# A gated cross-attention and expert kernel: another home order for its weights, and another order of a chunk's steps

## The chip, the cores and the metric

The kernel runs on one core of one Trainium2 chip. The metric is the device time of one execution in microseconds (us), the median of several runs. TensorE does the matmuls, VectorE (DVE), ScalarE (ACT) and GpSimd (POOL) the elementwise work, and SyncE (SP) issues nearly all DMAs, in order, waiting for each one's conditions before it goes to the next.

## The reference, cut to what matters

```
x: (2, 2048, 512)   ctx: (2, 154, 512)   16 heads of 64, MLP 2048, 8 experts of width 2048, top 256 tokens each
xa = layernorm(x)
q  = l2norm_heads(layernorm(xa) @ wq);  k = l2norm_heads(layernorm(ctx) @ wk);  v = layernorm(ctx) @ wv
h  = xa + (q @ k^T @ v) @ wo + bo                     # no softmax: linear, so k^T v is made once per batch
x  = x + tanh(g1) * (h + gelu(layernorm(h) @ w1 + b1) @ w2 + b2)
z  = layernorm(x);  S = softmax(z @ Wg^T)
per batch and expert e: I, G = top_k(S[:, e], 256)
    out[I] += G * (gelu(z[I] @ W1[e] + b1[e]) @ W2[e] + b2[e])
x  = x + tanh(g2) * out
```

## The kernel before, in words

Every f32 operand of a large product is split into two fp16 parts, high and low: ACT writes the high part (a scaled copy) and DVE the low part (what is left). Each product is three fp16 passes (high-high, high-low, low-high). So each weight that arrives by DMA costs one ACT copy and one DVE subtraction before TensorE can use it.

**Prologue** (`FRONT`, `prologue_schedule`). Context keys and values, the folded matrices W (letters `m`, `W`), and the attention of chunk 0.

**Phases 0 to 7, the dense MLP.** The 4096 tokens are 8 chunks of 4 tiles of 128. Phase g runs the MLP of chunk g: 16 hidden blocks `hidden(g, s)` (12 matmuls into `ph`, L1711) and 16 `down(g, s)` (12 matmuls into `py`, L1746), each with a gelu and a copy on ACT (L1091, L1100) and a split on DVE (L1532) between. A phase has 32 slots: even slots issue a hidden block, odd slots a down. `phase_events(g)` puts the other work into the slots; each engine goes through the same list in the same order and executes its own part of each event. Beside chunk g's MLP, chunk g+1's attention is made, tile by tile (j = 0..3):
- `r`, `u`: row statistics of x, and `pair_stats` for two tiles (18 small DVE operations in a chain, L1234 to L1242).
- `N`, `Q`: DVE normalises (L1253, L1248); POOL scales and shifts (L884, L886; L890).
- `a`: ACT copies the high part (L1057), DVE makes the low part (L1293), SP turns both by a DMA transpose into `xT` (L783).
- `B`, `C`: two products with wq (24 matmuls from `xT`); ACT squares them, DVE sums the squares (L1188) and normalises the heads (up to L1197).
- `d`: ACT copy (L1062), DVE low part (L1299), DMA transpose into `qT` in `sb_qreg` (L790).
- `F`: 24 matmuls from `sb_qreg`, then DVE adds the attention (L1262) and takes the norm; POOL the affine steps (L896 to L900); `g`: high and low parts, transposed into `xnT` for the next phase.
- `Y`, `y`, `Z`, `e`, `L`: the norm of the chunk before (g-1) (`y_deviations` begins at L1320), its parts (L1077, L1310), its store to `z_scratch` and its transpose, and the router's logits (L1802).

In phase 0 the dense weights w1, w2 still arrive: 32 pieces of 256 KB through a ring of `DENSE_RING = 3` buffers (`load_dense`), two of them converted at the end of each odd slot (`dense_hi` L1008, `dense_lo` L1172). The first 6 are converted in the prologue.

**Phases 8 to 18, the experts.** `ITEMS` lists them: six half items of 256 tokens (experts 0, 1, 2 and batch 0 or 1), then five full items of 512 tokens. Tokens are gathered by POOL and transposed by SP (`T`). A "group" is 512 KB each of W1 and W2 for two hidden blocks; its four conversions (two on ACT: L1111, L1115; two on DVE: L1537, L1540) run as one event `v`. `conversions()` writes down order, home and slot of each group. Homes before: w1/w2's own space (expert 0, "None") and a ring of `MW_RING = 4` buffers in `sb_wq_wp`; raw groups land in two buffers in `sb_wp`. The threshold search for the top 256 (`kc`, `k`: an 8-step search, L1360 and a matmul L1813; `pt` L1809) and the lists of chosen tokens (`O`, `M`, L1433) run in slots too: for batch 0 in phases 5 to 7, for batch 1 in phases 8 to 11.

Of the kernel before, what the change touches and what calls it, by code (L numbers as in the profile page):

```python
# [107 lines left out]
def conversions():  # L108


    order = [(1, 0, 0), (1, 1, 1), (0, 0, None), (0, 1, None), (0, 2, None), (1, 2, 2), (0, 3, None), (1, 3, 3)]
    order += [(0, m, None) for m in range(4, GROUPS)]
    at = {(DENSE - 1, s): [n] for n, s in enumerate((1, 3, 5, 8, 12, 14, 17, 19, 21, 25, 29))}
    at[DENSE, 3] = [11]
    use = {(DENSE + i, m): order.index((0, m, None)) for i in (0, 4) for m in range(GROUPS)}
    use.update({(DENSE + 1, m): order.index((1, m, m)) for m in range(4)})
    ring = 4

    def load(e, m, g, slot, *used):
        nonlocal ring  # L120
        order.append((e, m, ring))
        at.setdefault((g, slot), []).append(len(order) - 1)
        ring += 1
# [3 lines left out]
    for m in range(4, 8):  # L127
        load(1, m, DENSE + 1, (5, 9, 13, 17)[m - 4], 1)
    for m in range(8):
        load(2, m, DENSE + (1 if m < 3 else 2), (21, 25, 29, 1, 5, 9, 13, 17)[m], 2, *((3,) if m >= 4 else ()))  # L130
# [1828 lines left out]
```

## Time and profile before

| | us |
|---|---|
| median of 3 runs (lowest, highest) | 1923.58 (1921.94, 1926.44) |
| profiled execution, its own time | 1933.89 |
| its span, first to last instruction | 1930.7 |
| TensorE busy | 1795.1 (93%) |
| DVE busy | 1272.4 (66%) |
| ACT busy | 679.2 (35%) |
| POOL busy | 426.8 (22%) |

The busy time is the union of an engine's instructions. A granted clock of 1.00 is 2.4 GHz, and a stretch at the other level, 1.2 GHz, pulls a window's mean below 1.00; matmuls in such a stretch take twice as long and still count as busy. Phases begin, in this execution, at 172.6 (phase 0), 325.6, 456.9, 586.6, 716.2, 845.9, 982.9, 1119.7 (phase 7), 1207.6 (phase 8, first expert item), 1261.7, 1311.0, 1362.9, 1405.7, 1450.0, 1495.7 us; from there four full items follow up to the end.

### The profile page before, as it was taken

The page shows a single profiled execution, that of the slowest core. Times are in us where ns is not written, and L with a number is a line of the kernel's source. Part 1 is how long each engine was busy: PE and PEld are TensorE (multiplying, and loading weights), DVE is VectorE, ACT ScalarE, POOL GpSimd, SP SyncE. Part 2 cuts the span into 40 slices and gives each one's busy share as a digit, 9 for nine tenths or more (in the row PEclk, how much of TensorE's full clock was granted, in tenths as well). Part 3 has the DMA queues.
Part 4 walks back from the last instruction along what each step waited for, and adds up shares of the span by engine and source line. Part 5 has one row for each costly group of instructions (what it writes and reads, how often), then busy time and mean ns, then how long its engine had stood idle before and what let it go on. Part 6 is the DMA issues. An engine that isn't in the chain of part 4 may idle for free.

```text
span 1930.7 us, 25498 instructions
## 1 busy us (share of the span) xinstructions
PE 1795.1 (93%) x9460; PEld 875.0 (45%) x9460; DVE 1272.4 (66%) x2961; ACT 679.2 (35%) x1035; POOL 426.8 (22%) x319
## 2 busy tenths in 40 slices
PE   4877899999999999998999999889999999999997
PEld 2343333444444444444443444556666444444443
DVE  7777767776777768767787777578546454545342
ACT  3113333222222222232222245445545444444442
POOL 3222221322322323223222201011211211303021
PEclk9889999999999999999999999999999999999999
DMA  5202243322334332333222257446655555555451
GB/s 202 81 11 95 65 108 82 64 57 55 71 71 110 69 74 43 72 61 68 58 54 56 61 169 207 121 129 194 158 132 143 155 125 152 142 131 157 110 136 22
DMA packets 284504, 196.63 MB, mean 102 GB/s; under 512 B 191378, under 2 KB 238626, under 8 KB 284126
## 3 DMA queue, kind: packets, MB, share of 16 engines
q1 hardware_dynamic: 277214, 178.23, 34.9%
q0 software_dynamic: 7168, 16.78, 4.6%
q8 instruction: 75, 1.23, 0.3%
q14 instruction: 47, 0.39, 0.1%
HBM read 121.57 MB, written 27.26 MB: 77 GB/s over the span
## 4 chain that ended last, share of the span: by engine, by line
PE 61%; DVE 26%; DMA 5%; ACT 3%; issue 3%; POOL 1%; SPq 1%; POOLq 0%; ACTq 0%; DVEq 0%
PE ph L1711 24%; PE py L1746 24%; PE pa L1711 10%; DVE sb_hreg L1532 3%; DMA sb_qreg<-sb_wp 2%; DVE sb_wp L1299 2%; DVE sb_nwt L1159 2%; DVE sb_nwt L1157 2%; DVE sb_nwt L1188 1%; DVE sb_qreg L1197 1%; DVE sb_nwt L1161 1%; DMA sb_xT<-sb_wp 1%; DVE sb_qb_xh L1248 1%; ACT sb_hreg L1100 1%; PE py L1711 1%
## 5 line engine op out<-in xcount | busy, mean ns | idle before, releaser
L1532 DVE SCALAR_TENSOR_TENSOR sb_hreg<-sb_hreg 128x512 f16<-128x512 f32 (+1 forms) x304 | 218.4, 719 | 389.0 <-ACT sb_hreg L1100 388.4
L1711 PE MATMUL ph<-sb_arena,sb_w 128*128 128x512 f16 (+1 forms) x1920 | 403.5, 361 | 11.0 <-DVE sb_w L1172 9.3
L1746 PE MATMUL py<-sb_w,sb_hreg 128*128 128x512 f16 x1728 | 400.6, 381 | 7.6 <-DVE sb_hreg L1532 7.5
L1746 PE MATMUL py<-sb_wq_wp,sb_hreg 128*128 128x512 f16 x1320 | 309.0, 380 | 12.5 <-DVE sb_hreg L1532 12.5
L1711 PE MATMUL ph<-sb_arena,sb_wq_wp 128*128 128x512 f16 (+1 forms) x1728 | 315.6, 334 | 0.0
L1711 PEld LDWEIGHTS ph<-sb_arena,sb_w 128*128 128x128 f16 x1920 | 187.2, 98 | 202.9 <-issue 13.4
L1746 PEld LDWEIGHTS py<-sb_w,sb_hreg 128*128 128x128 f16 x1728 | 166.8, 98 | 205.0 <-DVE sb_hreg L1532 12.1
L1095 ACT ACTIVATE sb_hreg<-ph,sb_b1m 128x256 f32<-128x256 f32 (+1 forms) x176 | 100.1, 569 | 375.3 <-PE ph L1711 375.3
L1711 PEld LDWEIGHTS ph<-sb_arena,sb_wq_wp 128*128 128x128 f16 x1728 | 169.7, 98 | 135.3 <-issue 0.8
L1711 PE MATMUL pa<-sb_wq_wp,sb_xT 128*128 128x512 f16 x768 | 181.0, 394 | 19.9 <-DMA sb_xT<-sb_wp 12.9
L1746 PEld LDWEIGHTS py<-sb_wq_wp,sb_hreg 128*128 128x128 f16 x1320 | 127.1, 98 | 159.1 <-DVE sb_hreg L1532 18.0
L1091 ACT ACTIVATE sb_hreg<-ph,sb_b1d 128x512 f32<-128x512 f32 x128 | 87.5, 683 | 280.7 <-PE ph L1711 280.5
L1100 ACT ACTIVATE sb_hreg<-sb_hreg 128x512 f16<-128x512 f32 (+1 forms) x304 | 170.9, 562 | 9.7
L1711 PE MATMUL pa<-sb_wq_wp,sb_qreg 128*128 128x512 f16 x672 | 151.3, 382 | 19.6 <-DMA sb_qreg<-sb_wp 14.9
L945 POOL DMA_INDIRECT out_dram<-sb_arena,sb_rows_out x32 | 52.6, 1644 | 505.1 <-DVE sb_arena L1557 499.0
L1711 PEld LDWEIGHTS pa<-sb_wq_wp,sb_xT 128*128 128x128 f16 x768 | 76.6, 101 | 120.5 <-issue 27.6
L1040 ACT ACTIVATE sb_sq<-pa 128x512 f32<-128x512 f32 x64 | 38.2, 597 | 260.1 <-PE pa L1711 175.2
L896 POOL TENSOR_TENSOR sb_arena<-sb_arena,sb_rows 128x512 f32<-128x512 f32 x32 | 40.5, 1266 | 376.8 <-DVE sb_arena L1266 376.8
L884 POOL TENSOR_TENSOR sb_qb_xh<-sb_qb_xh,sb_rows 128x512 f32<-128x512 f32 x32 | 60.2, 1880 | 241.6 <-DVE sb_qb_xh L1253 241.6
L1711 PEld LDWEIGHTS pa<-sb_wq_wp,sb_qreg 128*128 128x128 f16 x672 | 65.0, 98 | 103.9 <-issue 17.6
L1537 DVE SCALAR_TENSOR_TENSOR sb_wq_wp<-sb_wp,sb_wq_wp 128x1024 f16<-128x1024 f32 x68 | 83.0, 1220 | 13.8 <-ACT sb_wq_wp L1111 13.8
L1540 DVE SCALAR_TENSOR_TENSOR sb_wq_wp<-sb_wp,sb_wq_wp 128x1024 f16<-128x1024 f32 x68 | 82.7, 1217 | 0.0
(234 smaller groups left out, 1783.7 us busy)
## 6 DMA issues: line engine op xcount, KB each, us to landing
sb_wp<-in_L_ffn_W_dram SPq DMA_DIRECT2D x152, 512.0 KB, 4.4
sb_xin<-in_x_dram SPq DMA_DIRECT2D x32, 256.0 KB, 2.8
out_dram<-sb_arena SPq DMA_DIRECT2D x32, 256.0 KB, 2.2
...
```

Of the source, the lines that this page charges most:

```text
L884: ch(pool.tensor_tensor(xh, xh, g1r, ALU.mult))
L896: pool.tensor_tensor(a, a, tb2r, ALU.add).then_inc(acc_ready, 1)
L945: pool.indirect_dma_start(out=out_rows[:, :], out_offset=bass.IndirectOffsetOnAxis(ap=rows_out[:, e, at:at + 1], axis=0), in_=y, in_offset ...
L1091: act.activation(gf[:, s % 2, :], ph[:, s % 2, :], ACT.Gelu, bias=b1d[:, s:s + 1], scale=QK_BACK).then_inc(gelu_done, 1)
L1095: act.activation(gf[:, s % 2, 0:N], ph[:, s % 2, 0:N], ACT.Gelu_apprx_tanh, bias=bias, scale=QK_BACK).then_inc(gelu_done, 1)
L1100: act.activation(hT[:, s % 2, 0, 0:N], gf[:, s % 2, 0:N], ACT.Copy, scale=HS).then_inc(h_high, 1)
L1157: ch(TT(w, y, y, ALU.mult))
L1532: STT(hT[:, i, 1, 0:N], gf[:, i, 0:N], HS, hT[:, i, 0, 0:N], ALU.mult, ALU.subtract).then_inc(h_split, 1)
L1537: STT(lo, raw_up(n), WS, hi, ALU.mult, ALU.subtract).then_inc(mw_lo, 1)
L1540: STT(lo, raw_down(n), WS, hi, ALU.mult, ALU.subtract).then_inc(mw_lo, 1)
L1711: x = mm(out, lhs(a, k), rhs(b, k), start=(k == 0 and i == 0), stop=(k == n - 1 and i == 2))
L1746: x = mm(py[:, q, :], hT[:, s % 2, a, j * P:(j + 1) * P], w_of(b), start=(s == 0 and i == 0), stop=(s == FT - 1 and i == 2))
```

## The change

1. Dense weights: the ring has 4 buffers, and 8 of the 32 pieces land once in the 8 tiles of `wo_raw`, space in the arena that is free after the last W of each; one piece is converted in each slot of phase 0, ahead of the slot's other events (before: two at the end of each odd slot). The store of `WP1` is cut in three, the first part right after W9. `add_attention` of chunk 1 and `turn_xn(1, 0)` wait until the pieces in their space are converted.
2. Chunk slots: the first tile's `N`, `Q` and `a` of chunk 1 move into the prologue; `a` of tile 1 goes from slot 6 to 5 and ahead of `y_deviations`; `u` (`pair_stats`) for tiles 2 and 3 goes from slot 1 to 7; `d` of tiles 1 and 2 one slot earlier, and `N`, `Q` of the next tile behind it.
3. The last chunk's `Z` in phase 8: its own high-copy event `h`, two more buffers for its parts in `QREG`, the transpose ahead of the store, and L, the softmax and the search some slots later.
4. Expert groups: up and down halves are events of their own, each with a slot; more homes (`x` in the arena, `z` over z, zT and sq, `q` in `QREG`, and the ring of four, and w1/w2's eight), three groups of expert 1 converted already in phase 8, and one of the four groups of expert 2 that were loaded twice is kept (75 groups, not 76).

```diff
-DENSE_RING = 3
+DENSE_RING = 4
-         "D3 E3 m3 f2 w0 W8 W9 F3 G2 w1 f3 W10 W11 W12 W13 W14 W15 G3 w2 w3 w4 w5 r2 r3")
+         "D3 E3 m3 f2 w0 W8 W9 F3 G2 w1 f3 W10 W11 W12 W13 W14 W15 G3 n0 w2 w3 w4 w5 a0 r2 r3")
...
+    g = DENSE - 1
+    for n, (e, m) in enumerate(((1, 0), (1, 1), (0, 0), (0, 1), (0, 2), (1, 2), (0, 3), (1, 3), (0, 4), (0, 5), (0, 6))):
+        group(e, m, ("r", m) if e else ("w", m), (1,) if e else (0, 4), g, (1, 3, 5, 8, 12, 14, 17, 19, 21, 25, 29)[n])
+    g = DENSE
+    group(0, 7, ("w", 7), (0, 4), g, 10, 13)
+    group(1, 4, ("x", 0), (1,), g, 15, 17)
+    group(1, 5, ("z", 0), (1,), g, 20, 21)
+    group(1, 6, ("q", 0), (1,), g, 32, 33)
+    g = DENSE + 1
+    group(1, 7, ("r", 0), (1,), g, 4, 8)
+    group(2, 0, ("r", 1), (2,), g, 10, 14)
+    group(2, 1, ("r", 2), (2,), g, 18, 20)
+    group(2, 2, ("r", 3), (2,), g, 24, 28)
+    group(2, 3, ("z", 0), (2, 3), g, 36)
...
+    if g + 1 < DENSE:
+        put(5, ("a", g + 1, 1))
+    if 1 <= g < DENSE:
+        put(5, ("y", g - 1))
...
-            for off, name in ((0, "a"), (2, "B"), (2, "C"), (4, "d"), ((8, 7, 7, 8)[j], "F"), ((11, 10, 10, 11)[j], "g")):
-                if name != "a" or j or g == 0:
-                    put(b + off, (name, g + 1, j))
+            for off, name in ((2, "B"), (2, "C"), ((4, 3, 3, 4)[j], "d"), ((8, 7, 7, 8)[j], "F"), ((11, 10, 10, 11)[j], "g")):
+                if j == 0 and off == 4:
+                    put(START[1] - 3, ("N", g + 1, 1), ("Q", g + 1, 1))
+                put(b + off, (name, g + 1, j))
+                if j in (1, 2) and off == 3:
+                    put(b + off, ("N", g + 1, j + 1), ("Q", g + 1, j + 1))
...
-        put(1, ("u", g + 1, 1))
+        put(7, ("u", g + 1, 1))
...
-            put((5, 6, 10, 11)[j], ("Z", 7, j))
-            put((7, 8, 11, 12)[j], ("e", 7, j))
-            put((11, 12, 14, 15)[j], ("L", 7, j))
-        put(16, ("s1", 1), ("ex", 1), ("s2", 1), ("px", 1))
+            put((5, 6, 8, 10)[j], ("Z", 7, j))
+            put((6, 7, 9, 11)[j], ("h", 7, j))
+            put((7, 8, 10, 12)[j], ("e", 7, j))
+            put((12, 14, 16, 18)[j], ("L", 7, j))
+        put(19, ("s1", 1), ("ex", 1), ("s2", 1), ("px", 1))
...
+                    if g == 0 and p == 3:
+                        for i in range(FILL + CT, FILL + CT + DENSE_RING):
+                            load_dense(i)
+                    if g == 0 and FILL + CT + DENSE_RING <= p + 9 < len(dense):
+                        load_dense(p + 9)
...
+                    if g == 0 and p + 6 < len(dense):
+                        dense_lo(p + 6)
                     for e in PLAN[g][p]:
                         event(e)
-                    if g == 0 and p % 2 == 1:
-                        for i in (p + 5, p + 6):
-                            if i < len(dense):
-                                dense_lo(i)
```

## Rows read from the trace of the kernel before

**Rows 1.** Windows by phase: stretch, length, busy us of PE, PEld, DVE, ACT, POOL, PEclk, DMA, GB/s
```profile
172.60:325.50 152.90, 134.59 (x576) 57.20 (x577) 107.22 (x246) 51.23 (x83) 38.70 (x26) 0.94 0.38 98
325.50:457.00 131.50, 127.42 (x610) 57.41 (x609) 94.94 (x245) 36.56 (x56) 35.63 (x24) 0.99 0.30 65
457.00:586.60 129.60, 125.50 (x609) 56.79 (x608) 94.89 (x245) 36.56 (x56) 35.62 (x24) 1.00 0.31 66
...
845.90:982.90 137.00, 129.61 (x628) 58.96 (x627) 106.97 (x264) 39.34 (x59) 38.06 (x28) 0.99 0.27 60
982.90:1119.70 136.80, 129.18 (x615) 57.45 (x616) 103.47 (x249) 36.04 (x55) 32.68 (x22) 0.98 0.26 56
...
1207.60:1261.70 54.10, 47.27 (x339) 30.88 (x338) 29.17 (x70) 21.08 (x41) 4.66 (x6) 0.97 0.40 108
...
1311.00:1362.90 51.90, 48.17 (x421) 32.53 (x420) 42.23 (x117) 23.52 (x43) 8.44 (x6) 0.97 0.57 167
```
**Rows 2.** Waits of PE in phase 0: waiting line, what ended it, us, times, longest
```profile
PE ph L1711 <- DVE sb_w L1172: 9.3, 5, 3.9
PE py L1746 <- DVE sb_hreg L1532: 3.1, 3, 2.4
PE pa L1711 <- DMA sb_xT<-sb_wp: 3.0, 2, 2.1
PE pa L1711 <- DMA sb_qreg<-sb_wp: 1.9, 1, 1.9
```
**Rows 3.** Waits of PE in phase 2
```profile
PE pa L1711 <- DMA sb_qreg<-sb_wp: 3.1, 2, 2.0
PE pa L1711 <- DMA sb_xT<-sb_wp: 1.0, 1, 1.0
```
**Rows 4.** Waits of PE in phase 5
```profile
PE pa L1711 <- DMA sb_xT<-sb_wp: 2.6, 1, 2.6
PE pa L1809 <- DVE sb_qreg L1197: 1.7, 1, 1.7
PE pa L1711 <- DVE sb_logit L1496: 1.5, 1, 1.5
```
**Rows 5.** Waits of PE in phase 6
```profile
PE pa L1711 <- DMA sb_xT<-sb_wp: 3.3, 1, 3.3
PE pa L1711 <- DMA sb_qreg<-sb_wp: 3.0, 2, 1.9
PE pa L1813 <- DVE sb_qreg L1197: 1.1, 1, 1.1
```
**Rows 6.** Waits of PE in phases 8 to 10
```profile
PE py L1746 <- DVE sb_hreg L1532: 11.6, 13, 2.3
PE pa L1802 <- DMA sb_xT<-sb_xn: 3.2, 2, 2.9
```
**Rows 7.** Timeline of DVE in phase 2: start, us, line, out<-in, [idle before]
```profile
466.33 0.16 DVE L1234 TENSOR_SCALAR sb_nwt<-sb_mv 128x2 f32<-128x2 f32 x1
...
472.14 0.16 DVE L1242 SCALAR_TENSOR_TENSOR sb_stat<-sb_stat 128x2 f32<-128x2 f32 x1
...
484.29 1.10 DVE L1157 TENSOR_TENSOR sb_nwt<-sb_nwt 128x4 f32<-128x4 f32 x1
...
490.39 0.69 DVE L1293 TENSOR_TENSOR sb_wp<-sb_qb_xh,sb_wp 128x512 f16<-128x512 f32 x1 [1.22 <-ACT sb_wp L1057]
...
507.22 2.22 DVE L1299 TENSOR_TENSOR sb_wp<-sb_qreg,sb_wp 128x1024 f16<-128x1024 f32 x1
```
**Rows 8.** Timeline of POOL and of PE in the same stretch
```profile
480.77 3.25 POOL L884 TENSOR_TENSOR sb_qb_xh<-sb_qb_xh,sb_rows 128x512 f32<-128x512 f32 x1 [13.02 <-DVE sb_qb_xh L1253]
...
513.94 5.34 PE L1711 MATMUL pa<-sb_wq_wp,sb_qreg 128*128 128x512 f16 x24 [1.12 <-DMA sb_qreg<-sb_wp]
```
**Rows 9.** DMA issues over the span: size, median us to landing
```profile
sb_qreg<-sb_wp SPq DMA_TRANSPOSE x28, 4.3
```
**Rows 10.** Costliest groups: one low-part conversion of half an expert group
```profile
L1537 DVE SCALAR_TENSOR_TENSOR sb_wq_wp<-sb_wp,sb_wq_wp 128x1024 f16<-128x1024 f32 x68 | 83.0, 1220 | 13.8 <-ACT sb_wq_wp L1111 13.8
```

More of the change, by code:

```diff
@@ L108, in conversions @@
 def conversions():
[L111 to L123, printed above, removed]
+    order, at, use = [], {}, {}
@@ L124, in load, with group @@
+    def group(e, m, home, used, g, up, down=None):
+        order.append((e, m, home))
+        for half, slot in enumerate((up, up if down is None else down)):
+            at.setdefault((g + slot // SLOTS, slot % SLOTS), []).append((len(order) - 1, half))
         for i in used:
             use[DENSE + i, m] = len(order) - 1
[L127 to L130, printed above, removed]
@@ new lines, in conversions @@
+    g = DENSE
[9 more added lines that the diff above has]
+    group(2, 3, ("z", 0), (2, 3), g, 36)
+    g = DENSE + 2
+    group(2, 4, ("r", 0), (2, 3), g, 6, 8)
+    group(2, 5, ("r", 1), (2, 3), g, 12)
@@ new lines, in conversions @@
+    group(2, 6, ("r", 2), (2, 3), g, 18)
+    group(2, 7, ("r", 3), (2, 3), g, 21, 22)
+    g = DENSE + 3
+    for n in range(3):
+        group(2, n, ("r", n), (3,), g, (5, 10, 14)[n], (8, 12, 16)[n])
+    for m, home in enumerate((("r", 3), ("z", 0), ("r", 0), ("r", 1), ("r", 2), ("w", 0), ("w", 1), ("w", 2))):
+        group(1, m, home, (5,), g, (18, 22, 26, 33, 37, 41, 45, 49)[m], (20, 24, 28, 35, 39, 43, 47, 51)[m])
+    homes = [("w", m) for m in range(GROUPS)] + [("r", k) for k in range(MW_RING)]
@@ L139, in conversions @@
+    for n in range(GROUPS * (len(ITEMS) - HALVES)):
+        i, m = HALVES + n // GROUPS, n % GROUPS
+        group(ITEMS[i][0], m, homes[(n + 3) % len(homes)], (i,), DENSE + i - 1, 24 + 4 * m)
     return order, at, use
 def group_order(g):
-    return [4, 5, 6, 7, 0, 1, 2, 3] if g == DENSE + 3 else list(range(GROUPS))
+    return [4, 5, 6, 7, 3, 0, 1, 2] if g == DENSE + 3 else list(range(GROUPS))
 def phase_events(g):
@@ L421, in z_parts @@
         def z_parts(c, j):
+            if c == CHUNKS - 1 and j > 1:
+                return QREG[:, (j - 2) * D:(j - 1) * D].bitcast(F16)
             return (z[:, 1, :], xn[:, :])[two(c, j)].bitcast(F16)
@@ L797, in turn_xn @@
                 sp.wait_ge(n_lo, 4 * (c - 1) + j + 1)
+                if c == 1 and j == 0:
+                    sp.wait_ge(dn_lo, max(i for i in range(FILL, FILL + CT) if dense_at(i) >= DENSE_RING + 4) + 1)
                 if c >= 2:
@@ L808, in turn_tokens @@
                 sp.wait_ge(h_ready, FT * (readers[-1] + 1))
+                if i == 2:
+                    sp.wait_ge(s2_done, GROUP_END[AT_HOME["x"][0]])
                 sp.dma_start_transpose(out=both_parts(buf)[:, :, at:at + P], in_=zg[:, q, :]).then_inc(s_tT[q], 16)
+            first, ends = slice(4096, 5120), (slice(0, 4096), slice(5120, 8192))
+            sp.wait_ge(kv_done, KV["W", CT + 1] + 1)
+            sp.dma_start(wp_rows[:, first], WP1[:, first]).then_inc(s_wst[0], 16)
+            for i in (DENSE_RING + 1, FILL, FILL + 1, DENSE_RING + 2, DENSE_RING + 3):
+                load_dense(i)
+            turn_x(1, 0)
             sp.wait_ge(kv_done, KV["W", B * CT - 1] + 1)
-            sp.dma_start(wp_rows, WP1[:, :]).then_inc(s_wst, 16)
+            for part in ends:
+                sp.dma_start(wp_rows[:, part], WP1[:, part]).then_inc(s_wst[1], 16)
+            for i in range(FILL + 2, FILL + CT):
+                load_dense(i)
             for g in range(PHASES):
@@ L1676, in _ @@
                         split_hidden(g, f)
+                    if g == 0 and p + 6 < len(dense):
+                        dense_lo(p + 6)
                     for e in PLAN[g][p]:
                         event(e)
-                    if g == 0 and p % 2 == 1:
-                        for i in (p + 5, p + 6):
-                            if i < len(dense):
-                                dense_lo(i)
                 if g < DENSE:
```

192 lines of the change are left out of this document (103 added, 89 removed).

## The prediction, made before the changed kernel was seen

> **What bounds the kernel now.** I read the busy times first, then windows by phase, then the waits of TensorE in each phase, then the timeline of one steady phase. TensorE is busy 1795.1 of 1930.7 us, so every gain must come out of its 136 us of idleness or out of stretches in which it runs at 1.2 GHz. The windows [rows 1] sort the phases. Phases 2, 3 and 4 are alike: 129.6 us with 125.5 busy. Phase 0 has the same matmuls and takes 152.9, phase 1 131.5, phases 5 and 6 137. Clock losses follow from the same rows: (1 - granted clock) x length is 0.06 x 152.9 = 9.2 us in phase 0, 1.3 in phase 1, 1.4 and 2.7 in phases 5 and 6, 1.6 each in phases 8 and 10 (phase 9, 49.3 long, has the same 0.97, so 1.5). From phase 11 to the end TensorE waits for 5 us in all, and the last 14 us are the final scatter; the change touches neither.
>
> What ends the waits differs by phase. Phase 0: the low parts of dense weights [rows 2]. Phases 1 to 4: only three waits of 1.0, 1.1 and 2.0 us, one for xT and two for qT of tiles 1 and 2 [rows 3]. Phases 5 and 6: the same ones, grown, and a search matmul behind the head normalisation [rows 4, 5]. Phases 8 to 10: DVE's split, late behind weight conversions of 2 x 1.22 us and search steps of 2.4 us, and the transposes of the last z [rows 6, 10].
>
> **Phase 0.** The conversions become one per slot, ahead of the slot's events, where two stood at the slot's end; a hidden block's weights are then converted 4 slots ahead instead of 3 minus whatever DVE does there. 8 pieces no longer wait for a ring buffer. All 9.3 us [rows 2] should go; what it costs is nothing in DVE time (the same 26 conversions), and SP's loads at slots 11 to 22 wait only for a conversion one slot back. The first `a` comes in the prologue, so the 3.0 us for xT go; the qT wait of 1.9 stays in some form (below), call it 2.1. Of 3.1 for the split, 2.4 is the first gelu of the phase; it loses its wait for a dense load but gains `a0`, behind POOL: DVE N, POOL 2.6 to 4.6, ACT 0.6, x low 0.7, statistics 1.7, gelu and split: about 180 us as before. So 9.3 + 3.0 + 1.9 + 0.7 - 2.1 = 12.8. Bounds: 8 (half of the dense waits come back as DVE being late) to 17 (all waits shown). Clock: five low stretches cost 9.2; I take 3 of 5 as gone, 5.5 (0 to 9.2). Phase 0: 18.3.
>
> **Tile 1 in phases 1 to 4.** This is the step that I trust least. `pair_stats` runs from 466.33 to 472.30, 6.0 us (it met one POOL operation; 4.9 without) [rows 7], in a stretch where DVE would otherwise mostly wait for B and C: taking it away brings tile 0's normalisation forward by only 1.8 us. N of tile 1 then leaves DVE at 479.0 instead of 480.7. POOL needs 3.25 + 1.27 behind it [rows 8], so ACT's copy ends at 484.3, DVE's low part at 485.0 instead of 491.1 [rows 7], and xT lands near 488, 5 us before it is wanted: that wait (1.0) goes. But DVE, in order, now stands still for POOL, about 3 us from 481.5. Then `y_deviations` 3.2 (5.2 in the trace, where two of its small operations took 1.1 and 1.2 beside POOL [rows 7]), split, Z and its low part 2.6, to 490.8; then `pair_stats` in slot 7, 4.9 to 6.0, to 495.7 to 496.8; split 0.7; tile 0's attention and norm 5.0; two sums of squares with ACT between 2.0; normalisation 3.6; ACT 1.0; low part 1.2: 509.3 to 510.4 against 509.4 in the trace. Plus 4.3 to land [rows 9]: 513.6 to 514.7. TensorE wants it at 513.94 - 1.12 - 0.99 = 511.8 [rows 8]. Wait 1.8 to 2.9, against 2.1 for both waits before. I take 2.1: no gain, no loss; bounds -1 and +3 per phase, the upper if POOL contention hits the longer chain as it hit L1157 (1.10 for 0.16) [rows 7].
>
> A row of the trace shows a DVE operation of 0.16 us at 1.10 us while POOL ran [rows 7, 8]. The Trainium skill ("GPSIMD Engine Reference", Key points) says that GpSimd shares its SBUF interfaces with VectorE and contends with DVE instructions that have two SBUF inputs, as many in `pair_stats` and `y_deviations` have. By it, moving 18 such operations from beside one POOL operation to slot 7, where POOL is idle in this trace, would even be a small gain (1.1 us a phase); the trace agrees with the contention, and shows nothing on slot 7 after the change.
>
> **Tile 2 in phases 1 to 4.** `d` moves from slot 15 to 14 and N, Q of tile 3 go behind it. In the trace normalisation ends at 530.45, low part at 535.1 (with N, Q, a split, and POOL beside it). After: split 0.7, ACT's copy hidden or 0.4, low part 1.2: 532.8, landed 537.1, wanted 537.6. The 2.0 us wait [rows 3] goes; x of tile 3 is made later but is wanted 5.3 us after qT. Four phases x 2.0 = 8.0 (0 to 8), and phase 1's clock loss 1.3: 9.3.
>
> **Phases 5 and 6.** Here the softmax and a search step stand in slot 1 as well, so `pair_stats` did delay B's sum, by some 5 us in both. Without it the 1.7 and 1.1 us waits of search matmuls [rows 4, 5] go. xT's 2.6 and 3.3 go. Tile 2's 1.5 and 1.9 go. The same walk for tile 1 as above, begun 5 us earlier and with a search step of 2.5 us in phase 6, leaves waits of 1.4 and 3.6 for qT, where 0.7 and 1.0 stood. Phase 5: 2.6 + 1.7 + 1.5 - 0.7 = 5.1; phase 6: 3.3 + 1.1 + 1.9 - 2.6 = 3.7. Clock: 1.4 and half of 2.7. Together 11.5 (3 to 16).
>
> **Phases 8 to 10.** Halves give DVE 1.22 us blocks instead of 2.44; phase 9 has 4 groups and two halves instead of 7 groups, since three are made in phase 8, where DVE is busy 29.2 of 54.1. The last z has its own buffers, so 3.2 us of waiting for transposes go. Of 11.6 us for splits [rows 6] I take half, 5.8 (0 to 10), and half of 4.7 of clock loss, 2.4: 11.4. The group left out is 2.4 us of DVE and 2.1 of ACT in phase 11, and 1 MB of DMA, all under a TensorE that waits 0.7 there: nothing. Phase 12 takes over 4 groups of conversions (about 10 us of DVE), in a phase where TensorE waits for 0.6 us in all: nothing, bounds -2 and +3. Homes are free when their conversion comes: each is last read at least two slots before, by the slot lists. Rotating 12 homes in the full items: they do not wait now: nothing.
>
> **Sum.** 18.3 + 9.3 + 11.5 + 11.4 = 50.5 us. Against the profiled execution: 1933.9 - 50.5 = 1883. It lies 10.3 above the median of the runs; I carry the difference over: 1923.6 - 50.5 = 1873. The bounds added in quadrature give about -22 and +12 around it.
>
> **Rivals.**
> 1. DVE is late for tile 1 (x low part waiting for POOL, then `pair_stats` ahead of the attention). Price +3 us in each of phases 1 to 6, so 18: 1891. For: the walk above ends within 1 us of this side. Against: tile 0's sums wait for TensorE anyway at 500.
> 2. The expert part gives nothing: conversions go to phase 8 slots 10 to 33, beside softmax, search start and their ACT table loads, and splits are late there instead. 11.4 not won and 2 lost: 1887. For: DVE is busy 42.2 of 51.9 us in phase 10 [rows 1] and keeps most of that. Against: halves shorten every block.
> 3. The clock stays: waits shrink but low stretches come as often. 5.5 + 1.3 + 2.8 + 2.4 = 12 not won: 1885. For: waits of 2.0 us have a low stretch behind them in phase 1 and none in phases 2 to 4 [rows 1], so it hangs on more than the wait. The Trainium skill ("TensorE: Matmul & The Clock Gate", HAM oscillation) says that idle gaps throw TensorE back to half rate and that the loss is half the throttled time; the half agrees with [rows 1], where phase 1 is 1.9 longer than phase 2.
> 4. Slower than before: DVE's lateness spreads beyond qT to the split. DVE's new burden between slots 5 and 9 is 6.0 + 3 us; if all 9 came onto TensorE's path in seven chunk phases (the split L1532 late for `down`), it would be 63 - 50.5 = 12 slower: 1936. It decides from about 7 us a phase. Against: the split of slot 8 is ready near 497 and wanted at 504.7.
> 5. The dense part does not do what it says: DVE, not loads, is behind, and late conversions stay at 5 us of 9.3, with their clock loss: 10 not won: 1883. For: L1172 as the releaser, not a DMA [rows 2]. Against: the new place is ahead of the work that made it late.
>
> **How the numbers follow.** Forecast as summed 0.50 (1860 to 1884), rival 1 0.15, rival 2 0.11, rival 3 0.11, rival 5 0.09, rival 4 0.04. Two of rivals 1 to 3 together give about 1900. Range 1855 to 1901. A measurement of this kernel tells 0.2% (4 us) from no change. Faster: all but rival 4 and a combination of the others that eats everything: 0.94; same 0.02; slower 0.04.
>
> **What would show it.** Right: phase 0 near 135 us with no wait on L1172; phases 2 to 4 at 127.6 with one wait for qT (tile 1) of about 2 and none for xT; phases 5 and 6 near 131 and 132; L1813 and L1809 without waits; phases 8 to 10 near 143 together instead of 155, no wait on `sb_xT<-sb_xn`. Wrong: a qT wait of 5 us in each phase, waits for `sb_hreg` in phases 0 to 6, dense waits that remain, an ACT wait ahead of a conversion with gelus queued behind it, or phases 11 to 13 longer than before.

## The result, and the profile after

The changed kernel takes 1867.14 us (median of 4 runs, 1866.74 to 1868.91) against 1923.29 us for the kernel before (4 runs, 1921.94 to 1926.44): ratio 0.9699, 95% interval 0.9683 to 0.9715, so 3.0% faster. The forecast was 1873, range 1855 to 1901. The profiled execution took 1868.9 us with a span of 1867.0; TensorE is busy for 1774.1 of them (95%), DVE for 1260.4, ACT for 678.4, POOL for 424.1.

Windows of the changed kernel by phase, columns as in [rows 1]: phases 0, 2, 5 and 6, then phases 8 to 10 in one window, then phase 14 to the end.

```profile
173.10:307.10 134.00, 127.64 (x576) 56.64 (x577) 103.92 (x246) 50.92 (x83) 40.12 (x26) 0.97 0.41 102
...
433.60:560.00 126.40, 125.45 (x610) 57.01 (x609) 93.73 (x245) 36.53 (x56) 34.41 (x24) 1.00 0.32 68
812.80:943.10 130.30, 127.56 (x627) 58.84 (x626) 103.75 (x264) 39.41 (x59) 37.32 (x28) 1.00 0.28 63
943.10:1071.90 128.80, 125.76 (x616) 56.95 (x615) 103.52 (x249) 36.10 (x55) 32.26 (x22) 1.00 0.27 60
...
1160.10:1299.60 139.50, 132.76 (x1019) 89.77 (x1018) 108.48 (x232) 71.99 (x129) 22.99 (x18) 1.00 0.57 159
...
1432.70:1867.00 434.30, 419.79 (x2113) 192.48 (x2111) 196.29 (x312) 177.34 (x237) 74.45 (x58) 0.99 0.48 126
```

Beside [rows 1], phase 0 went from 152.9 to 134.0, phase 2 from 129.6 to 126.4, phases 5 and 6 from 137.0 and 136.8 to 130.3 and 128.8, phases 8 to 10 from 155.3 (54.1, 49.3 and 51.9) to 139.5. From phase 14 on nothing moved (435.0 to 434.3). The granted clock is 1.00 in every phase but 0 and the last.

Waits of TensorE in phase 0 of the changed kernel (waiting line, what ended the wait, us, times, longest), the answer to [rows 2]:

```profile
PE py L1808 <- DVE sb_hreg L1601: 3.9, 1, 3.9
PE ph L1773 <- DVE sb_wp L1713: 1.6, 1, 1.6
PE pa L1773 <- DVE sb_qb_xh L1327: 1.0, 1, 1.0
PE pa L1773 <- DMA sb_qreg<-sb_wp: 1.0, 1, 1.0
PE pa L1773 <- DMA sb_xT<-sb_wp: 0.5, 1, 0.5
```

The 9.3 us for dense low parts (then L1172, now L1237) are gone. What is left is mainly the first split of the phase. Next, the same view of phase 5, which answers to [rows 4]; the second row stands alone in phase 2, where it is the only wait over 0.15 us, in place of the three of [rows 3]:

```profile
PE pa L1871 <- DVE sb_qreg L1262: 1.9, 1, 1.9
PE py L1808 <- DVE sb_hreg L1601: 0.9, 1, 0.9
```

And phases 8 to 10, which answer to [rows 6]: splits at 3.9 us where 11.6 stood, and no transpose in the list.

```profile
PE py L1808 <- DVE sb_hreg L1601: 3.9, 7, 1.1
PE pa L1878 <- DVE sb_qb_xh L1578: 1.2, 1, 1.2
PE ph L1773 <- issue: 1.1, 1, 1.1
...
```

The row left out is a wait of 0.4 for a search step.

Tile 1 was the step trusted least. The next three fences are the timeline of phase 2 after the change, which answers to [rows 7, 8] when 23.35 us are added: DVE, then POOL, then TensorE.

```profile
455.87 1.75 DVE L1601 SCALAR_TENSOR_TENSOR sb_hreg<-sb_hreg 128x512 f16<-128x512 f32 x1
457.55 2.29 DVE L1366 TENSOR_TENSOR sb_wp<-sb_qreg,sb_wp 128x1024 f16<-128x1024 f32 x1
459.76 1.75 DVE L1360 TENSOR_TENSOR sb_wp<-sb_qb_xh,sb_wp 128x512 f16<-128x512 f32 x1
461.43 0.15 DVE L1387 TENSOR_SCALAR sb_nwt<-sb_mv 128x4 f32<-128x4 f32 x1
...
466.05 0.16 DVE L1299 TENSOR_SCALAR sb_nwt<-sb_mv 128x2 f32<-128x2 f32 x1
...
470.77 0.16 DVE L1307 SCALAR_TENSOR_TENSOR sb_stat<-sb_stat 128x2 f32<-128x2 f32 x1
...
481.41 1.29 DVE L1262 TENSOR_TENSOR sb_qreg<-pa,sb_nwt 128x512 f32<-128x512 f32 x2
483.82 1.23 DVE L1366 TENSOR_TENSOR sb_wp<-sb_qreg,sb_wp 128x1024 f16<-128x1024 f32 x1 [1.12 <-ACT sb_wp L1122]
484.96 0.54 DVE L1318 TENSOR_SCALAR sb_qb_xh<-sb_xin,sb_mv,sb_stat 128x512 f32<-128x512 f32 x1
```

```profile
455.57 1.51 POOL L945 TENSOR_TENSOR sb_qb_xh<-sb_qb_xh,sb_rows 128x512 f32<-128x512 f32 x1 [11.16 <-DVE sb_qb_xh L1318]
...
458.71 2.25 POOL L951 TENSOR_TENSOR sb_qb_xh<-sb_qb_xh,sb_rows 128x512 f32<-128x512 f32 x1
```

```profile
486.61 2.76 PE L1808 MATMUL py<-sb_w,sb_hreg 128*128 128x512 f16 x12 [0.88 <-DVE sb_hreg L1601]
489.44 5.34 PE L1773 MATMUL pa<-sb_wq_wp,sb_qreg 128*128 128x512 f16 x24
```

The q low part (L1366) ends at 485.04, which is 508.4 in the times of before; the prediction had 509.3 to 510.4. The q matmuls at 489.44 start straight after `down`, with no wait of their own: issued at 485.07 and 4.3 us on its way, the transpose of q lands inside the stretch that a late split (0.88) opens.

### The profile page after: what moved, and what is told of

Same layout as the page of the kernel before. It is cut to its first block, busy times and chain, and to the rows that moved or that the text cites. A ratio compares the mean times of both kernels' runs of the same rounds, so it can differ in the third digit from the quotient of the medians.

```text
span 1867.0 us, 25607 instructions
## 1 busy us (share of the span) xinstructions
PE 1774.1 (95%) x9460; PEld 872.7 (47%) x9460; DVE 1260.4 (68%) x2959; ACT 678.4 (36%) x1033; POOL 424.1 (23%) x319
## 3 DMA queue, kind: packets, MB, share of 16 engines
q8 instruction: 75, 1.23, 0.3%
## 4 chain that ended last, share of the span: by engine, by line
PE 73%; DVE 19%; ACT 3%; issue 2%; DMA 1%; POOL 1%; SPq 0%; POOLq 0%; ACTq 0%; DVEq 0%
PE ph L1773 29%; PE py L1808 29%; PE pa L1773 12%; DVE sb_hreg L1601 2%; DVE sb_nwt L1224 1%; DVE sb_wp L1366 1%; DVE sb_nwt L1222 1%; DVE sb_qreg L1262 1%; DVE sb_nwt L1226 1%; DVE sb_nwt L1253 1%; PE py L1773 1%; PE pa L1905 1%; DVE sb_wp L1360 1%; DVE sb_w L1237 1%; ACT sb_sq L1100 1%
## 5 line engine op out<-in xcount | busy, mean ns | idle before, releaser
L1808 PE MATMUL py<-sb_w,sb_hreg 128*128 128x512 f16 x2412 | 558.0, 380 | 13.2 <-DVE sb_hreg L1601 13.1
L1773 PE MATMUL ph<-sb_arena,sb_w 128*128 128x512 f16 (+1 forms) x2664 | 560.6, 361 | 1.6 <-DVE sb_wp L1713 1.6
L1773 PEld LDWEIGHTS ph<-sb_arena,sb_w 128*128 128x128 f16 x2664 | 259.0, 98 | 270.5 <-DVE sb_wp L1713 1.8
L1808 PEld LDWEIGHTS py<-sb_w,sb_hreg 128*128 128x128 f16 x2412 | 233.2, 98 | 289.8 <-DVE sb_hreg L1601 19.2
L1007 POOL DMA_INDIRECT out_dram<-sb_arena,sb_rows_out x32 | 52.3, 1634 | 468.9 <-DVE sb_arena L1623 461.9
L1808 PE MATMUL py<-sb_wq_wp,sb_hreg 128*128 128x512 f16 x564 | 133.1, 379 | 4.3 <-DVE sb_hreg L1601 4.3
L1773 PE MATMUL ph<-sb_arena,sb_wq_wp 128*128 128x256 f16 (+1 forms) x840 | 132.9, 309 | 1.1 <-issue 1.1
L1773 PEld LDWEIGHTS ph<-sb_arena,sb_wq_wp 128*128 128x128 f16 x840 | 81.9, 98 | 50.1 <-issue 1.8
L1606 DVE SCALAR_TENSOR_TENSOR sb_w<-sb_wp,sb_w 128x1024 f16<-128x1024 f32 x78 | 92.3, 1220 | 9.1 <-ACT sb_w L1182 9.1
L1808 PEld LDWEIGHTS py<-sb_wq_wp,sb_hreg 128*128 128x128 f16 x564 | 54.1, 98 | 63.1 <-DVE sb_hreg L1601 6.8
L1606 DVE SCALAR_TENSOR_TENSOR sb_wq_wp<-sb_wp,sb_wq_wp 128x1024 f16<-128x1024 f32 x62 | 76.1, 1251 | 9.8 <-ACT sb_wq_wp L1182 9.8
```

What stands on the lines that cost most here:

```text
L1007: pool.indirect_dma_start(out=out_rows[:, :], out_offset=bass.IndirectOffsetOnAxis(ap=rows_out[:, e, at:at + 1], axis=0), in_=y, in_offset ...
L1606: STT(lo, src, WS, hi, ALU.mult, ALU.subtract).then_inc(mw_lo, 1)
L1773: x = mm(out, lhs(a, k), rhs(b, k), start=(k == 0 and i == 0), stop=(k == n - 1 and i == 2))
L1808: x = mm(py[:, q, :], hT[:, s % 2, a, j * P:(j + 1) * P], w_of(b), start=(s == 0 and i == 0), stop=(s == FT - 1 and i == 2))
```

## The experiments

Costs below are (ratio of the run - 0.9699) x 1924 us, since the runs come from several sets; the intervals of the ratios are about 0.002 to each side, 4 us.

**The kernel before, run again.** No edit.

> The kernel before, unchanged, profiled once more. Its first profiled execution lies 10 us above its median. If that is its own, this one comes near 1923 with a TensorE clock above 0.981 or fewer and shorter waits; if profiling costs 10 us, it comes near 1933 again with the same low-clock stretches.

Measured: 1922.7 us, span 1920.6, 11 us under the first profiled execution (10 by the spans) and 0.6 under the median: the surplus was the first execution's own. Its phase 1:

```profile
324.90:454.60 129.70, 125.62 (x609) 56.92 (x608) 94.91 (x245) 36.57 (x56) 35.62 (x24) 1.00 0.30 66
```

The waits of TensorE are the same in every phase within 0.1 us up to phase 4 but phase 0 (19.8 there, 18.7 here); phase 1, 131.4 long at clock 0.99 in the first execution, is 129.7 long at 1.00 here, phase 5 135.5 where it was 137.0, and phases 8 to 10 150.7 where they were 155.3 (1.4 of it less waiting in phase 8). So most of the 10 us by which the first profile stood above the median were stretches at 1.2 GHz that came or stayed away behind nearly the same waits.

**The slots of a chunk put back** (part 2 of the change: the order of `d`, `N` and `Q`; `u` in slot 1; `a` of tile 1 in slot 6).

```diff
-    if g + 1 < DENSE:
-        put(5, ("a", g + 1, 1))
...
-            for off, name in ((2, "B"), (2, "C"), ((4, 3, 3, 4)[j], "d"), ...
-                if j == 0 and off == 4:
-                    put(START[1] - 3, ("N", g + 1, 1), ("Q", g + 1, 1))
...
-                if j in (1, 2) and off == 3:
-                    put(b + off, ("N", g + 1, j + 1), ("Q", g + 1, j + 1))
...
+            for off, name in ((2, "B"), (2, "C"), (4, "d"), ...
+            if j < 3:
+                put(START[j + 1] - 3, ("N", g + 1, j + 1))
+                put(START[j + 1] - 3 + (j > 0), ("Q", g + 1, j + 1))
...
+        put(6, ("a", g + 1, 1))
...
-        put(7, ("u", g + 1, 1))
+        put(1, ("u", g + 1, 1))
```

> The changed kernel with the chunk slots of before in phases 0 to 6 (u in slot 1, a of tile 1 in slot 6 behind y_deviations, d of tiles 1 and 2 a slot later, N and Q of the next tile ahead of it); the first tile's steps stay in the prologue. Theory A (the parts of the change act each in its own phases): phases 1 to 4 go back from 126.4 to 129.6, phases 5 and 6 from 130.3 and 128.8 to 137, phase 0 loses about 4: in all 3.2 x 4 + 15 + 4 = 32 us above the changed kernel, about 1899. Theory B (phases 5 and 6 had gained from the clock alone, which stays high once the dense phase is even): only 3.2 x 5 + 8 = 24 us, about 1891.

Measured: 1908.86 us, ratio 0.9908 (0.9887 to 0.9928): 40 us. Phase 0 is 147.1 long, phases 1, 3 and 4 129.6 to 129.7 as before the change (phase 2 131.3), phases 5 and 6 135.1 and 136.1, phases 8 and 9 as after it (47.4 and 44.3). Theory A had 32; it falls short in phase 0, where 13.1 us went and it had 4. Phases 5 and 6 lost 12.1 where it had 15. Theory B's 24 is too little.

**The dense part put back** (part 1: ring of 3, no pieces in `wo_raw`, two conversions at the end of every second slot).

> The changed kernel with the dense weights as before: ring of 3, no piece in wo_raw, conversions in pairs at the end of odd slots. Theory A: phase 0 loses the dense waits again, 9 us, and 3 of its low-clock stretches, 5 us: 14 us above the changed kernel, 1881. Rival (the first tile's steps in the prologue and the other slots had removed most of phase 0's loss): under 6 us, below 1873.

Measured: 1887.68 us, ratio 0.9799 (0.9776 to 0.9822): 19 us where theory A had 14, all in phase 0 (154.9 against 134.0). Its waits there are 25.1 us, more than the 19.8 of the kernel before. They stand on the dense low parts and on what DVE does behind them:

```profile
PE ph L1769 <- DVE sb_w L1233: 9.9, 4, 3.9
PE py L1804 <- DVE sb_hreg L1595: 6.2, 3, 5.5
PE pa L1769 <- DVE sb_qb_xh L1323: 4.8, 2, 3.1
```

DVE, which ends TensorE's waits here, is itself held up by loads. In phase 0 of the kernel before, ACT's copy of a dense piece waits for the piece to arrive:

```profile
ACT sb_w L1008 <- DMA sb_zT<-in_L_xattn_w_dram: 29.4, 5, 9.8
ACT sb_w L1008 <- DMA sb_z<-in_L_xattn_w_dram: 27.6, 5, 8.2
```

Together that is 57 us; with the dense part back it is 48.0, after the change 2.4. So a row that names DVE as what ended a wait doesn't say that DVE's own work was the cause.

**The expert part put back** (part 4: whole groups in one slot, 76 loads, old homes).

> The changed kernel with the expert groups' old order, homes, slots, both halves together and the fourth reload. Theory A: phases 8 to 10 lose 8 to 10 us of waits for DVE's split and some clock, phases 11 to 13 change by under 1: 10 us above the changed kernel, 1877. Rival (what was won there is the last z's own buffers and the later search, not the groups): under 3 us, below 1870.

Measured: 1872.17 us, ratio 0.9712 (0.9693 to 0.9732): 2.5 us by the ratio, 5.0 by the medians, and not told apart from nothing by the intervals. The phases say where it sits: phase 9 is 46.9 (44.3 after the change), phase 10 45.5 (47.8), phase 11 47.1 (43.6), the last at a clock of 0.96. Phases 8 to 10 together are 139.7 long, 0.2 more than after the change, where theory A had 8 to 10 us of waits and some clock. The size lies between the two theories, and theory A had the place wrong.

**Part 2 taken apart: `u` alone, `a` alone, the order of `d`, `N`, `Q` alone.** Each of the three edits of the diff above by itself.

> The changed kernel with pair_stats back in slot 1 of phases 0 to 6, all else changed. Theory A (it is 4.9 us of DVE on tile 1's way in slot 7, and cost only 1.8 us on tile 0's way in slot 1): phases 1 to 4 get shorter by the 0.9 us split wait, phases 5 and 6 get back the waits of L1871/L1875 for the head normalisation, 1.7 and 1.1 more: from -3 to +2 us against the changed kernel. Rival (moving it is what freed the phases): phases 1 to 4 longer by 1 to 2 us each, 10 us in all.

> The changed kernel with a of tile 1 back in slot 6, behind y_deviations. Theory A: xT of tile 1 lands 4 to 5 us later, and since y_deviations is over earlier than in the kernel before (DVE does not stand still for POOL first), B of tile 1 waits 0 to 1 us in phases 1 to 4 and under 1 in 5 and 6: under 5 us in all. Rival (the early a is the main gain): the waits of 1.0, 2.6 and 3.3 us return: 10 us.

> The changed kernel with d of tiles 1 and 2 a slot later and N and Q of the next tile ahead of it, as before the change. Theory A: qT of tile 2 is waited for 2.0 us in each of phases 1 to 6 again, and tile 1's qT, behind pair_stats, N, Q and a split, 3 to 4 us: 5 us a phase, 30 to 35 us in all: most of what slots_back lost. Rival (only tile 2 suffers): 2 us a phase, 13 us.

Measured: `u` back in slot 1: 1864.74 us, ratio 0.9681 (0.9662 to 0.9699), 3 us faster than the changed kernel. `a` back in slot 6: 1870.88, ratio 0.9712 (0.9693 to 0.9731), 2.5 slower, not told from nothing; each of phases 1 to 5 is 0.5 longer. The order back: 1922.88 us, ratio 0.9982 (0.9971 to 0.9993): 54 us, nearly all that the change gained, with `u` and `a` in their new places. Theory A had 30 to 35 for it. Windows of the kernel with `u` in slot 1, phases 1 and 5:

```profile
306.30:431.40 125.10, 125.10 (x609) 57.15 (x608) 92.06 (x245) 36.53 (x56) 34.84 (x24) 1.00 0.30 67
806.80:938.30 131.50, 127.80 (x627) 58.77 (x626) 103.39 (x264) 39.31 (x59) 37.27 (x28) 1.00 0.28 63
```

Phases 1 to 4 have no wait at all and take 125.1, 1.3 less than after the change; phase 5 takes 1.2 more. The 0.88 us for the split is thus the price of `u` in slot 7, and no wait for q stood behind it. The split in question starts 52.3 us into phase 2 (485.87) with `u` in slot 7 and 50.8 us into it with `u` in slot 1.

Where the order back loses its time is to be seen in its phase 0 (window, then the first row of its waits) and in phase 3 (DVE, then TensorE):

```profile
172.80:320.00 147.20, 133.39 (x577) 57.97 (x578) 107.23 (x246) 50.94 (x83) 37.88 (x26) 0.93 0.37 93
```

```profile
PE pa L1772 <- DMA sb_qreg<-sb_wp: 9.8, 3, 4.5
```

```profile
637.97 1.29 DVE L1261 TENSOR_TENSOR sb_qreg<-pa,sb_nwt 128x512 f32<-128x512 f32 x2
639.18 0.54 DVE L1317 TENSOR_SCALAR sb_qb_xh<-sb_xin,sb_mv,sb_stat 128x512 f32<-128x512 f32 x1
...
640.09 1.76 DVE L1600 SCALAR_TENSOR_TENSOR sb_hreg<-sb_hreg 128x512 f16<-128x512 f32 x1
641.77 2.28 DVE L1365 TENSOR_TENSOR sb_wp<-sb_qreg,sb_wp 128x1024 f16<-128x1024 f32 x1
```

```profile
648.47 6.97 PE L1772 MATMUL pa<-sb_wq_wp,sb_qreg 128*128 128x512 f16 x24 [3.59 <-issue]
```

In the old order N and Q of the next tile stand ahead of the q low part of this one. That delays it three times: by N and Q themselves (0.9 us), by the split behind them, which beside the POOL operation that N starts takes 1.76, and by POOL beside the low part itself, 2.28 instead of the 1.23 at 483.82 in the changed kernel. From the end of the head normalisation (639.3) to the end of the low part (644.0) it is 4.8 us; in the changed kernel, where ACT's copy of q is waited for instead, it is 2.3 (482.7 to 485.0). The 2.5 between them are about what TensorE waits more here (3.6 for q against 0.9 for a split). The new order lets POOL begin after the low part. The q transposes of phase 0 wait 9.8 us in three waits, and the clock does the rest: 7% of 147.2 is 10.3 us lost, against 3.4 (0.025 x 134.0) after the change. Over phases 0 to 6 the kernel is 54 us longer, 34 of it more waits. That is theory A's size; the clock, which it did not count, is most of the rest: it is at 0.97, 0.96, 0.99 and 0.97 in phases 1 to 4, which had been at 1.00.

**Part 1 taken apart: the ring alone, the order alone.** The ring (3 buffers, no pieces in `wo_raw`, one conversion per slot kept):

```diff
-DENSE_RING = 4
+DENSE_RING = 3
...
-        FILL = 2 * DENSE_RING
+        FILL = 10 ** 6
```

> The changed kernel with a ring of 3 and no piece in wo_raw, but with one conversion ahead of each slot's events as changed. Theory A (DVE's order was late, not the loads): under 4 us above the changed kernel. Rival (a load goes out only when the piece two or three before it is converted, and SP holds it behind transposes, so ACT and DVE wait for it at the head of each slot and hold up everything): 10 us or more, half or more of the 20 that the whole dense part is worth.

The order (ring of 4 kept), in the conversions of ACT and of DVE, with the loads of phase 0 issued in pairs to match:

```diff
-                    if g == 0 and p + 6 < len(dense):
-                        dense_lo(p + 6)
                     for e in PLAN[g][p]:
                         event(e)
+                    if g == 0 and p % 2 == 1:
+                        for i in (p + 5, p + 6):
+                            if i < len(dense):
+                                dense_lo(i)
```

> The changed kernel with its deeper ring and fill of the dense weights kept, and only the order inside a phase-0 slot put back: conversions two at a time behind the slot's events, every second slot, as before. The whole dense part put back cost 20.5 (1887.7), the ring alone 5.7 (1872.8). Theory (the order carries the gain, since a split behind the two conversions and the chunk's work is what PE waits for): 1880 to 1884, phase 0 at 148 to 154 with waits of PE over 18. Rival (ring and order only pay together, so that either alone loses most of it): putting back the order alone costs as little as the ring alone, 1871 to 1875, phase 0 at 138 to 141.

Measured: ring back 1872.80 us, ratio 0.9726 (0.9708 to 0.9745), 5 us, phase 0 at 138.0; order back 1878.10, ratio 0.9746 (0.9728 to 0.9763), 9 us, phase 0 at 141.6. Neither theory of either run had the number: both lie between the theory and its rival. The two costs are not told apart by their intervals; the lengths of phase 0 tell them apart (4.0 and 7.6 more). Waits of phase 0 with the order back, then with the ring back:

```profile
PE ph L1779 <- DVE sb_w L1241: 6.7, 3, 2.9
PE py L1814 <- DVE sb_hreg L1605: 4.6, 3, 3.9
```

```profile
PE py L1800 <- DVE sb_hreg L1593: 6.8, 2, 5.6
PE pa L1765 <- DVE sb_qb_xh L1321: 2.5, 2, 1.4
```

With the order back the dense low part is late again, though ACT waits only 2.8 us for loads. With the ring back it is not the low part that is late but what stands behind the conversions on ACT and DVE, because ACT waits for loads again, 22.4 us in phase 0. The first of these waits stands ahead of the first gelu, whose split then comes 5.6 late instead of 3.9:

```profile
177.86 0.63 ACT L1062 ACTIVATE sb_w<-sb_zT 128x512 f16<-128x512 f32 x1 [4.73 <-DMA sb_zT<-in_L_xattn_w_dram]
```

In phase 0 the two cost 4.0 and 7.6 us alone and 20.9 together, so some 9 us are lost only when both are back: either alone saves them.

**The last chunk's z put back** (part 3: buffers, order of store and transpose, slots of Z, L, softmax and search).

```diff
-            put((5, 6, 8, 10)[j], ("Z", 7, j))
-            put((6, 7, 9, 11)[j], ("h", 7, j))
-            put((7, 8, 10, 12)[j], ("e", 7, j))
-            put((12, 14, 16, 18)[j], ("L", 7, j))
+            put((5, 6, 10, 11)[j], ("Z", 7, j), ("h", 7, j))
+            put((7, 8, 11, 12)[j], ("e", 7, j))
+            put((11, 12, 14, 15)[j], ("L", 7, j))
...
-            if c == CHUNKS - 1 and j > 1:
-                return QREG[:, (j - 2) * D:(j - 1) * D].bitcast(F16)
```

> The changed kernel with its third part put back: the last chunk's z in its old buffers, stored before it is transposed, and the old slots of Z, h, L, the softmax and the search steps in phases 7 to 9. Theory (this part is what shortened phase 8, from 51.2 at full clock with 1.55 and 0.34 waited for the transposes of x to 47.4; putting the slots or the experts back left 47.4): phase 8 at 50 to 51.5, phase 9 and 10 within 2 us of now, 1870 to 1872. Rival (phase 8's waits went with the half loads of the expert weights, and z's slots only matter beside whole loads): phase 8 at 47.4 to 48.5, 1867 to 1868.

Measured: 1878.14 us, ratio 0.9749 (0.9733 to 0.9764): 10 us, and 6.7 in the spans of the two profiles. Phase 8 is 52.8 (47.4 after the change), phase 9 45.9 (44.3), phase 10 48.7 (47.8). The theory named the right phase and half of the cost. Its waits in phases 8 to 10:

```profile
PE py L1799 <- DVE sb_hreg L1592: 6.6, 10, 1.1
PE pa L1855 <- DMA sb_zT<-sb_z: 2.7, 2, 2.2
PE pa L1855 <- DMA sb_xT<-sb_xn: 1.9, 2, 1.5
```

**Both halves of an expert group in one slot** (homes, ring and loads of part 4 kept).

```diff
-        for half, slot in enumerate((up, up if down is None else down)):
+        for half, slot in enumerate((up, up)):
```

> The changed kernel with its homes, ring and loads of the expert weights kept, but both halves of a group converted in the same slot, so that one split waits behind two conversions again. The whole expert part put back cost 5.0: phase 9 +2.6, phase 10 -2.3, phase 11 +3.5 (waits of 0.59 to 2.03 for a split of the hidden rows). Theory A (the halves carry it): 3 to 6 over the changed kernel, 1870 to 1873, with the waits for a split at 1.3 to 2.3 back in phases 9 to 13. Theory B (the left out reload and the freer homes carry it, each half costing its 1.26 wherever it stands): within 1.5 of the changed kernel, 1866 to 1868.6.

Measured: 1874.86 us, ratio 0.9731 (0.9716 to 0.9747): 6 us. Phases 9, 10 and 12 grew by 1.4, 2.6 and 1.2. Waits over phases 8 to 12:

```profile
PE py L1808 <- DVE sb_hreg L1601: 6.5, 14, 1.5
PE pa L1878 <- DVE sb_qb_xh L1578: 2.3, 1, 2.3
```

Theory A's size holds, and the longest wait for a split is back at 1.5; of the 2.6 in phase 10 some 1.5 are clock (0.97 there). To take the halves out of part 4 costs 6, to take out the whole part 2.5 to 5. The intervals do not part the two; if there is a difference, slots that were chosen for half blocks would explain it, which no run shows.

**A version meant to beat both**: `u` in slot 1 but for phase 5, and the first `a` in slot 0 of phase 0 (its `a0` leaves the prologue's list).

```diff
-        put(7, ("u", g + 1, 1))
+        put(7 if g == 5 else 1, ("u", g + 1, 1))
...
+    if g == 0:
+        put(0, ("a", 1, 0))
```

> The changed kernel with two edits: tile 1's pair statistics u go back to slot 1 in every phase but phase 5 (where slot 7 stays), and the first add-and-copy a(1,0) moves from the lists of the prologue into slot 0 of phase 0, behind the first split. Theory (DVE's and POOL's place decides): with u in slot 1 phases 1 to 4 took 125.1 instead of 126.4 and phase 5 131.5 instead of 130.3; so phases 1 to 4 at 125.1 and phase 5 at 130.3 give 4 x 1.3 = 5.2; and PE's first wait of the dense part for a split, 3.94 now and 2.38 in the kernel before, goes to about 2.4, 1.5 more. Together 6.7: 1860.4 against 1867.1, ratio to the kernel before 0.967. Rival A (u's slot only moves the wait between phases): phases 1 to 4 at 125.1 but phase 5 at 131.5, 1861.6 to 1863. Rival B (the first wait is not the a(1,0) but the conversions w2 to w5 and r2, r3 themselves): phase 0 stays at 134.0, the sum is 5.2, 1862. Rival C: a(1,0) in slot 0 makes the first q copy or the second split late, phase 0 over 135.

Measured: 1864.73 us (1863.46 to 1869.42), ratio 0.9689 (0.9670 to 0.9708). (`u` here and in the expectation is `pair_stats` for tiles 2 and 3.) The theory had 1860.4. The part on `u` came out: phases 1 to 4 take 125.1, phase 5 130.3. The part on `a` did not; phase 0 takes 134.9. DVE and TensorE around its first split:

```profile
177.24 2.35 DVE L1238 SCALAR_TENSOR_TENSOR sb_w<-sb_z,sb_w 128x512 f16<-128x512 f32 x2
...
181.13 1.26 DVE L1602 SCALAR_TENSOR_TENSOR sb_hreg<-sb_hreg 128x512 f16<-128x512 f32 x2
```

```profile
181.84 5.30 PE L1809 MATMUL py<-sb_w,sb_hreg 128*128 128x512 f16 x12 [3.35 <-DVE sb_hreg L1602]
...
191.13 4.04 PE L1774 MATMUL pa<-sb_wq_wp,sb_xT 128*128 128x512 f16 x18 [0.98 <-DMA sb_xT<-sb_wp]
```

The first high part of a gelu is now ready 2.8 us earlier (177.3 instead of 180.1), yet the split only 0.6: DVE comes to it through four conversions, of which the first two took about 1.76 each beside POOL, and two statistics (rival B). Besides, x of the first tile lands 0.98 us too late (rival C, in small). This version and the one with `u` in slot 1 alone are both ahead of the changed kernel by 2 to 3 us, and the intervals tell neither from it for certain, nor from each other.

## Why the prediction was right

The forecast was 5.9 us high on the median, and inside its range. The mechanism held in phases 0 to 6, but for the size of tile 1; in phases 8 to 10 the time came out and the part that made it did not. Point by point:

- **Phase 0**, 18.3 forecast: 152.9 - 134.0 = 18.9 measured. Waits 19.8 to 8.0 (12.8 forecast, 11.8 measured), clock loss 9.2 to 3.4 (5.5 forecast, 5.8 measured); all of the 3.4 lies between 180 and 190 us, where the clock was 0.66. Within it the first split came out at 3.9 where 2.4 was forecast: the prediction gave `a0` as its new cover, and the last run shows that four conversions beside POOL would have held it anyway. The transposes came out lower (xT 0.5, qT 1.0 for 2.1). The order alone is worth 7.6 us of phase 0 and the ring alone 4.0; the forecast rested the gain on both without parting them, and its rival 5 set DVE against the loads, where a load waits for a conversion to free its buffer and a conversion for its load.
- **Tile 1**, nothing forecast, mis-sized: the wait for q was to be 1.8 to 2.9 and there is none. What failed was `y_deviations` (3.2 forecast, 2.1 measured, from 461.43 to 463.56). The forecast took 5.2 us and left out the two operations that POOL had stretched to 1.1 and 1.2; a third, its first, was stretched too and stayed in, 1.25 where it takes 0.15 at 461.43 in the changed kernel:

```profile
482.81 1.25 DVE L1320 TENSOR_SCALAR sb_nwt<-sb_mv 128x4 f32<-128x4 f32 x1
```

None is stretched now, since POOL took 1.51 us for its first operation and not 3.25 and was done at 460.96, before the small operations began. `u` took 4.9, the lower of its bounds. The low part so came 0.9 to 2.0 earlier. In its place stands the split, 0.88, which the prediction had only in the rival of a slower kernel, and at 7 us.
- **Tile 2**, 2.0 a phase: gone. `d` ahead of N and Q does it: the run with the old order has waits of 3.6 (tile 1) and 1.9 (tile 2) in phase 3. The saving for both tiles is 3.3 a phase (129.7 to 126.4) where 2.0 was forecast; phases 1 to 4 gave 520.4 - 505.7 = 14.7, of which the clock in phase 1 is 1.7, against 9.3.
- **Phases 5 and 6**, 11.5 forecast: 273.8 - 259.1 = 14.7. The waits went from 14.8 to 5.7, 9.1 where the forecast had 8.8. The q waits of 1.4 and 3.6 came out at 0 and 0.3. Of the two waits of a search matmul one stayed (L1262, 1.9 in phase 5), and with `u` in slot 1 there are two of them, 2.8 together: in phase 5 slot 7 is the better place.
- **Phases 8 to 10**, 11.4 forecast: 155.3 - 139.5 = 15.8. The splits lost 7.7 of 11.6 (5.8 forecast), the clock all 4.7 (2.4 forecast), the transposes the 3.2 forecast. But the forecast had the wrong part do it: splits and clock were to come from the expert groups, and only the transposes from the last z. The run with z put back loses 7.9 in these phases, with splits at 6.6. The run with the expert part put back loses 0.2 (139.7 against 139.5), though its splits wait 2.0 longer:

```profile
PE py L1799 <- DVE sb_hreg L1592: 5.9, 10, 1.6
```

So the two parts alone give back 2.7 and 2.0 of the 7.7 us of split waits, and 3.0 come back only with both. Whether it is z's buffers, the order of store and transpose or the later softmax that the splits gain from was not taken apart.
- **Phases 11 to 13**, nothing forecast: 132.8 to 133.1. From there on 435.0 to 434.3.
- **The step from the profile to the median.** Between the profiled executions 65.0 us went, 14.5 more than forecast; on the medians 56.2 went, 5.7 more. The prediction took its 50.5 from the median, but 6.5 of it (1.3 + 2.8 + 2.4) are clock losses outside phase 0 that the first execution had and the median mostly lacks; the changed kernel's profile lies only 1.8 above its median. Against the second execution of the kernel before, the four groups of phases gave 18.1, 13.0, 11.8 and 11.2 us, for 18.3, 9.3, 11.5 and 11.4 forecast. That the last two agree so well is luck in part: by waits alone the forecast had 8.8 and 9.0 there, and clock losses that this execution only has in part stood in for the rest. The true miss is in phases 1 to 4, tile 1 above all.
- **The bounds.** Added in quadrature as they are written they give about 20 and 10, not 22 and 12; the range does not hang on it.

Rival 1 (DVE late for tile 1, 3 us a phase) is refuted by a wait of 0.9. Rival 2 is refuted in its time and its path, since phase 8 got shorter by 6.7 and its splits wait 1.8 (2.9 before); but its first words, that the expert part gives nothing, come near what the run with that part put back shows, 2.5 us. Rival 3 is refuted by a clock of 1.00 from phase 1 to 17, rival 5 since no dense wait is left, and rival 4 by the result.

The Trainium skill ("GPSIMD Engine Reference", Key points) has GpSimd contend with DVE instructions of two SBUF inputs. Here that is to be seen in both directions: beside POOL, two-input operations took 1.75 and 2.29 us where they take 0.68 and 1.23 alone, while the one-input Q (L1313, at 455.41) kept its 0.54. Small operations of one input did not keep theirs: L1320 above took 1.25 for 0.15 and ended with POOL's operation. The estimate made from it, that `u` in slot 7 gains 1.1 us a phase, has the wrong sign for TensorE: it costs 1.3 (126.4 against 125.1). The 1.1 itself is there, since with `u` back in slot 1 its second operation took 1.25 (at 441.04) and in slot 7 0.17; but in slot 1 DVE waits for matmuls anyway, and in slot 7 the whole chain of tile 1 comes 1.5 later, the split in it too.

That a low stretch runs at half rate, for which the prediction points at the 1.9 us of phase 1, is better seen in single rows: in the changed kernel 12 matmuls of `down` took 5.30 us in the low stretch (at 182.40) and 2.75 at 195.45. The 1.9 fits the rows of phase 1 only roughly, 0.01 x 131.5 = 1.3.

The costs of the parts put back one by one are 40, 19, 2.5 and 10, 71 in all, against 58 for the whole (0.0301 x 1924). The overlap is in phase 0, where slots and dense cost 13.1 and 20.9 and the kernel before lost only 18.9 to the new one: two causes of lateness partly cover each other. The old order of `d`, `N`, `Q` costs 54 alone but 40 with `u` and `a` put back too. In phases 1 to 4 TensorE waits 5.5 to 5.7 a phase in the one and 4.0 in the other, and in phase 3 the difference is tile 1's wait: 3.6 with `u` in slot 7, 1.1 with `u` and `a` put back too, against 1.9 and 2.0 for tile 2. So the 54 is the price of the old order beside the new places of `u` and `a`, not of the old order as such, and the prices of the three pieces (-3, 2.5, 54) do not add up to that of the part.
